# Routing of the third group spread over the attention, its last batch placed between expert loads, and shorter runs of gathers

## What was changed

- Routing of group 2 (tiles 0 to 15 after the attention, batches 0 to 7) is advanced from attention step 72 (batch 9) on, a little at a time; the statistics wait for the attention's sums only as far as they need. Half of its scaled rows (the second choice, k = 1) are made by VectorE into another buffer (`rows_vector`), the other half by ScalarE as before; their stores are issued in another order.
- The round of steps after batch 15 is gone from the attention; the last batch's normalisation, turn and projection and the gate's logits of batches 14 and 15 become side programs (`ending_tensor`, `ending_scalar`, `ending_vector`) between loads 46 to 49. These four loads (`BESIDE`) use another PSUM bank for the tail of the hidden columns, and the routing of group 3 begins four loads later.
- GpSimd: each load's gathers of group 1 wait until those of the load before have landed; gathers out of groups 0 and 1 during the attention go a pair at a time (`alone`). The tables of gathers change: 5 instead of 12 and 9 are issued ahead of the first load of a stage.

```diff
-        def norm_stats(eng, h, tiles, mean):
+        def norm_stats(eng, h, tiles, mean, added=0):
             for t in range(0, TH, 4):
+                wait(eng, s_add, min(added, 1) * (h * TH + t + 4) // 2)
...
-            for i in range(KT):
+            for i in range(TH if g == 2 else KT):
...
+        def rows_vector(eng):
+            eng.wait_ge(s_coef, 2 * 3)
+            eng.wait_ge(s_comb, GC * HALVES)
+            for t in range(TH):
+                eng.tensor_scalar(rows[:, 1, t, :], X[:, t, :], factor[:, 1, t:t + 1], offset[:, 1, t:t + 1],
+                                  ALU.mult, ALU.add).then_inc(s_xv, 1)
+                if t % 4 == 3:
+                    yield
...
             for i in range(g * NL, (g + 1) * NL):
                 _, l, w, row = load_of(i)
                 wait(eng, s_xt, i - XR + 1)
+                if NL < i < HALVES * NL:
+                    eng.wait_ge(s_xe[(i - 1) % XR], landed(i - 1))
...
+        def alone(eng, g, n):
+            if n % TOP_K == 0 and n > 0:
+                per = KT // GC
+                eng.wait_ge(s_gath[g % HALVES][(n - 1) // per], 16 * (per * (g // HALVES) + (n - 1) % per + 1))
...
+        def tail_bank(i):
+            return PS[7] if HALVES * NL <= i < HALVES * NL + BESIDE else PS[6]
...
         def attention_tensor(eng, side, ticks):
-            for n in range(-1, BATCH + 1):
+            for n in range(-1, BATCH):
...
+        def ending_tensor(eng):
+            values(eng, BATCH - 1, PAIRS // 2 - 1)
+            turn_raw(eng, BATCH - 2)
+            yield
+            gate_raw(eng, BATCH - 2)
+            yield
+            eng.wait_ge(s_lge, BATCH + 1)
+            turn_values(eng, BATCH, 0)
+            yield
+            turn_values(eng, BATCH, 1)
+            yield
+            turn_out(eng, BATCH)
+            yield
+            project(eng, BATCH)
+            yield
+            turn_raw(eng, BATCH - 1)
+            yield
+            gate_raw(eng, BATCH - 1)
+            yield
...
-            outs = expert_gpsimd(pool, 0, 1, 12, spread((0, 14, 2)),
-                                 spread((16, NL + 3, 2), (NL + 6, NL + 14, 1), (NL + 14, NL + 20, 2)),
+            outs = expert_gpsimd(pool, 0, 5, spread((0, 17, 2)),
+                                 spread((18, NL + 3, 2), (NL + 3, NL + 6, 1), (NL + 6, NL + 10, 1), (NL + 10, NL + 20, 2)),
...
-                wait(pool, s_exp2, PAIRS * (3, PAIRS)[n // (KT // 2)] + 2 * (n % (KT // 2)))
+                wait(pool, s_exp2, PAIRS * (2, PAIRS)[n // (KT // 2)] + 2 * (n % (KT // 2)))
+                alone(pool, 1, n)
...
-            outs = expert_gpsimd(pool, 2, 9, 8, spread((0, 2, 3), (2, 15, 2)),
+            outs = expert_gpsimd(pool, 2, 5, spread((0, 17, 2)),
...
-            attention_scalar(act, side, spans((116, 116, 17), (121, 121, 23), (122, 127, 2), (128, 135, 3)))
+            attention_scalar(act, side, spans((103, 103, 17), (113, 113, 23), (114, 119, 1), (120, 123, 2), (124, 124, 1)))
...
-            attention_tensor(pe, side, spans((120, 120, 39), (126, 126, 33), (128, 128, 2)))
-            turn_raw(pe, BATCH - 1)
-            gate_raw(pe, BATCH - 1)
+            attention_tensor(pe, side, spans((115, 115, 39), (122, 122, 33), (123, 125, 1)))
             for _ in side:
                 pass
-            pe.wait_ge(s_exp2, 2 * PAIRS * BATCH)
-            pe.wait_ge(s_ove, 2 * BATCH)
-            pe.wait_ge(s_add, BATCH)
-            pe.wait_ge(s_lge, BATCH + 2)
-            expert_tensor(pe, HALVES * NL, 2 * HALVES * NL, (route_tensor(pe, 3), by_load(2, TENSOR), 3 * NL - 2))
+            ending = ending_tensor(pe)
+            next(ending)
+            expert_tensor(pe, HALVES * NL, 2 * HALVES * NL,
+                          (route_tensor(pe, 3), by_load(2, BESIDE * (0,) + TENSOR), 3 * NL - 2),
+                          (ending, by_load(2, (1, 1, 1)), -1), between=((ending, by_load(2, (1, 1, 1, 1)), -1),))
...
-                             (side, spans((104, 105, 1), (107, 107, 1), (110, 110, 1), (112, 113, 1), (115, 115, 16), (117, 117, 2), (118, 118, 4),
-                                          (119, 119, 3), (120, 120, 15), (121, 121, 3), (122, 122, 4), (123, 123, 3), (124, 125, 1),
-                                          (126, 126, 2), (127, 127, 19), (130, 130, 1)), PAIRS * (BATCH + 1) - 1))
+                             (side, spans((72, 73, 1), (80, 81, 1), (88, 89, 1), (96, 96, 3), (97, 97, 1), (101, 101, 12),
+                                     (104, 106, 2), (108, 111, 1), (112, 112, 14), (116, 116, 1), (117, 119, 2),
+                                     (120, 120, 3), (121, 121, 2), (122, 123, 1), (124, 124, 2), (126, 126, 18)), None),
+                             (rows_vector(dve), spans((113, 114, 1), (115, 115, 2)), None))
...
-                          (second, by_load(2, VECTOR), 3 * NL - 2),
+                          (second, by_load(2, (1, 1, 1, 3, 16) + VECTOR[1:]), 3 * NL - 2),
```

More of the change, by code:

```diff
@@ L33 @@
 LEAD = 5
+BESIDE = 4
 KT = TOP_K * TH
@@ L203, in build @@
         s_slot, s_expert, s_lgread = sem("s_slot"), sem("s_expert"), sem("s_lgread")
-        s_coef = sem("s_coef")
+        s_coef, s_xv = sem("s_coef"), sem("s_xv")
         s_xn = [sem(f"s_xn{c}") for c in range(RG)]
@@ L287, in tiles_of_chunks, with route_norm @@
             return slice(chunks[0] * TH // GC, (chunks[-1] + 1) * TH // GC)
-        def route_norm(eng, n, h):
-            yield from norm_stats(eng, h, X[:, h * TH:(h + 1) * TH, :], mean[h][:])
+        def route_norm(eng, n, h, added=0):
+            yield from norm_stats(eng, h, X[:, h * TH:(h + 1) * TH, :], mean[h][:], added)
             yield from norm_root(eng, n, h, slice(0, TH), rstd[h][:])
@@ L340, in route_vector @@
             over_k = lambda a: a[h][:].unsqueeze(1).to_broadcast([P, TOP_K, TH])
-            wait(eng, s_xr, KT * g)
+            wait(eng, s_xr, rows_made(g))
+            wait(eng, s_xv, TH * int(g == 3))
             eng.tensor_tensor(factor[:], coef[:], over_k(rstd), ALU.mult).then_inc(s_coef, 1)
@@ L487, in route_scalar, with rows_made, first_rows_sync, last_rows_sync @@
                 if t % 4 == 3 and h == 1:
-                    eng.wait_ge(s_xr, KT * g + i + 1)
-                    rows_store(eng, h, i)
+                    eng.wait_ge(s_xr, rows_made(g) + i + 1)
+                    rows_store(eng, h, i, xn)
                 yield
-        def rows_sync(eng, g):
-            for i in range(3, KT, 4):
-                eng.wait_ge(s_xr, KT * g + i + 1)
-                rows_store(eng, g % HALVES, i)
-        def rows_store(eng, h, i):
+        def rows_made(g):
+            return KT * g - TH * int(g == 3)
+        def rows_vector(eng):
[6 more added lines that the diff above has]
+                    yield
+        def first_rows_sync(eng):
+            for i in range(3, KT, 4):
+                eng.wait_ge(s_xr, i + 1)
+                rows_store(eng, 0, i, xn)
+        def last_rows_sync(eng):
+            for k, c in ((1, 0), (1, 1), (0, 0), (1, 2), (1, 3), (0, 1), (0, 2), (0, 3)):
+                if k == 0:
+                    eng.wait_ge(s_xr, rows_made(2) + 4 * c + 4)
+                    rows_store(eng, 0, 4 * c + 3, xn)
+                else:
+                    eng.wait_ge(s_xv, 4 * c + 4)
+                    rows_store(eng, 0, TH + 4 * c + 3, rows[:, 1])
+        def rows_store(eng, h, i, made):
             t = i % TH
             eng.dma_start(routed_rows[h].rearrange("(t p) d -> p t d", p=P)[:, i - 3:i + 1, :],
-                          xn[:, t - 3:t + 1, :]).then_inc(s_xn[t // 4], 16)
+                          made[:, t - 3:t + 1, :]).then_inc(s_xn[t // 4], 16)
         def root_gpsimd(eng, n, h, t=slice(0, TH)):
@@ L620, in up @@
                 wait(eng, s_hidtail, i)
+                if i == HALVES * NL:
+                    eng.wait_ge(s_lgread, 2 * 3)
+                if i == HALVES * NL + BESIDE:
+                    eng.wait_ge(s_lge, 2 + BATCH)
                 for k in range(2):
-                    done = eng.matmul(PS[6][0:HT, k * n:(k + 1) * n],
+                    done = eng.matmul(tail_bank(i)[0:HT, k * n:(k + 1) * n],
                                       WR[:, r, (k + 1) * HIDDEN - HT:(k + 1) * HIDDEN], x, start=True, stop=True)
@@ L625, in up @@
                 wait(eng, s_hid, i - 1)
+                if i == HALVES * NL + 1:
+                    eng.wait_ge(s_ove, 2 * BATCH)
                 for c in range(HC - 1):
@@ L672, in expert_scalar @@
                     eng.wait_ge(s_tail, i + 1)
-                    eng.activation(act1[0:HT, i % 2, 2 * n:3 * n], PS[6][0:HT, 0:n], ACT.Silu).then_inc(s_acttail, 1)
+                    eng.activation(act1[0:HT, i % 2, 2 * n:3 * n], tail_bank(i)[0:HT, 0:n], ACT.Silu).then_inc(s_acttail, 1)
                 if i + 1 < last:
@@ L691, in expert_vector @@
                 wait(eng, s_y, i - 1)
-                eng.tensor_tensor(hidT[0:HT, i % 2, 2 * n:3 * n], PS[6][0:HT, n:2 * n], act1[0:HT, i % 2, 2 * n:3 * n],
```

(122 more changed lines are left out.)

## The program it belongs to

```python
x = x + 0.5 * ffn(layernorm(x))
x = x + attn(layernorm(x))      # 16 heads of 8, 256 x 256 scores per batch and head
x = x + 0.5 * ffn(layernorm(x))

def ffn(x):                     # 8 experts, top 2, hidden 352
    scores = softmax(x @ gate_w.T)
    sel = top_k(scores + expert_bias, 2)
    # each token's row, times its score, goes to both of its experts e
    h = silu(xe @ w1[e]) * (xe @ w3[e])
    return scatter_add(h @ w2[e])
```

## Baseline

| what | value |
|---|---|
| median of 3 runs | 769.71 us (769.31 to 771.06) |
| the profiled execution's own time | 770.72 us |
| its span | 768.9 us |
| TensorE busy (matmul) | 622.7 us, 81% |
| VectorE busy | 442.3 us, 58% |
| ScalarE busy | 395.7 us, 51% |
| GpSimd busy | 302.7 us, 39% |
| mean granted TensorE clock | 0.929 of full speed |

### Its profile

One profiled execution on the slowest core, in us unless ns is written; L12 is line 12 of the kernel. 1 busy time (PEld: TensorE's weight loads), 2 busy tenths in 40 slices (PEclk: granted clock), 3 DMA queues, 4 the chain that ended last, 5 costly groups with the idle time before them and its releaser, 6 DMA issues.

```text
span 768.9 us, 14744 instructions
## 1 busy us (share of the span) xinstructions
PE 622.7 (81%) x4966; PEld 469.3 (61%) x4966; DVE 442.3 (58%) x1147; ACT 395.7 (51%) x926; POOL 302.7 (39%) x313
## 2 busy tenths in 40 slices
PE   5259999999988789799889998875799999999200
PEld 5247898999866345455445554444599989999200
DVE  4846742225455899888988889874275322233111
ACT  0524655444423467678767787674447544444000
POOL 6057523665433226152000000102754177765474
PEclk9999999999999689999999999985799999999755
DMA  7255888887982544535334433015479788887332
GB/s 251 69 180 153 243 245 225 220 241 204 286 226 74 157 119 137 159 106 146 98 103 142 131 112 100 3 42 169 108 210 272 213 239 233 253 227 217 103 79 62
DMA packets 116298, 126.02 MB, mean 164 GB/s; under 512 B 12480, under 2 KB 99008, under 8 KB 115968
## 3 DMA queue, kind: packets, MB, share of 16 engines
q1 hardware_dynamic: 98256, 100.15, 43.7%
q0 software_dynamic: 9088, 18.63, 9.7%
q10 hardware_dynamic: 8880, 6.30, 2.5%
HBM read 89.37 MB, written 35.39 MB: 162 GB/s over the span
## 4 chain that ended last, share of the span: by engine, by line
PE 55%; DVE 19%; ACT 6%; issue 6%; DMA 5%; POOL 5%; SPq 2%; POOLq 0%; ACTq 0%; DVEq 0%
PE banks L639 12%; PE banks L617 9%; PE banks L627 8%; PE banks L622 8%; DVE mx L770 8%; PE banks L961 5%; POOL rows L555 4%; ACT PT L975 2%; PE banks L607 2%; PE banks L465 2%; DMA xe<-routed_rows,idx 2%; PE banks L934 2%; ACT oT L1018 2%; DMA X<-in_x 1%; DVE resid L757 1%
## 5 line engine op out<-in xcount | busy, mean ns | idle before, releaser
L535 POOL DMA_INDIRECT xe<-routed_rows,idx x156 | 150.9, 967 | 196.9 <-PE banks L607 95.5
L770 DVE TENSOR_REDUCE mx<-banks 128x2 f32<-128x512 f32 x256 | 163.5, 683 | 11.5 <-PE banks L936 10.6
L975 ACT ACTIVATE PT<-banks 128x512 f32<-128x512 f32 x256 | 140.6, 602 | 38.6 <-PE banks L947 36.4
L555 POOL DMA_INDIRECT rows<-slots_out,slot x128 | 123.5, 965 | 77.6 <-issue 26.2
L692 DVE TENSOR_TENSOR hidT<-banks,act 96x256 f32<-96x256 f32 (+1 forms) x92 | 34.9, 380 | 200.3 <-ACT act L673 200.2
L639 PE MATMUL banks<-WR,hidT 128*128 128x128 f32 x936 | 119.8, 275 | 0.6 <-ACT ye L682 0.6
L639 PEld LDWEIGHTS banks<-WR,hidT 128*128 128x128 f32 x936 | 111.9, 191 | 3.1 <-issue 1.0
L617 PE MATMUL banks<-xeT,WR 128*128 128x256 f32 (+1 forms) x368 | 88.1, 362 | 7.9 <-issue 3.7
L506 POOL TENSOR_TENSOR rough<-var,half_power 128x16 f32<-128x16 f32 (+2 forms) x10 | 19.2, 1920 | 183.1 <-DVE var L258 183.1
L627 PE MATMUL banks<-xeT,WR 128*128 128x256 f32 (+1 forms) x368 | 84.4, 352 | 0.0
L622 PE MATMUL banks<-xeT,WR 128*96 128x256 f32 (+1 forms) x368 | 84.3, 352 | 0.0
(11 more groups left out here) (155 smaller groups left out, 870.8 us busy)
## 6 DMA issues: line engine op xcount, KB each, us to landing
WR<-in_experts SPq DMA_DIRECT2D x92, 544.0 KB
stacks<-split SPq DMA_DIRECT2D x32, 384.0 KB
slots_out<-ye SPq DMA_DIRECT2D x156, 64.0 KB
QS<-stacks SPq DMA_DIRECT2D x64, 112.0 KB
KS<-stacks SPq DMA_DIRECT2D x64, 112.0 KB
routed_rows<-xn SPq DMA_DIRECT2D x16, 256.0 KB, 2.3
routed_rows<-xn ACTq DMA_DIRECT2D x16, 256.0 KB, 5.7
xe<-routed_rows,idx POOLq DMA_INDIRECT x156, 4.4
```

The lines of the kernel that those rows point to most:

```text
L535: eng.indirect_dma_start(xe[:, i % XR, a, :], None, routed_rows[h], bass.IndirectOffsetOnAxis(ap=idx[h][:, tile:tile + 1], axis=0))\
L555: eng.indirect_dma_start(rows[:, k, t, :], None, slots_out[h], bass.IndirectOffsetOnAxis(ap=slot[h][:, k, t:t + 1], axis=0))\
L770: eng.tensor_reduce(mx[:, :, e, pair], maxima_bank(f)[:, :].rearrange("p (q n) -> p q n", q=2), AX.X, ALU.max).then_inc(s_max, 1)
L975: eng.activation(PT[:, u % 4, 1 - k].rearrange("p t n -> p (t n)"), PS[f % 3], ACT.Exp, scale=scale).then_inc(s_exp2, 1)
```

## Expected

The prediction saw one serial chain as the bound between attention and second expert stage, VectorE limiting until the maxima end. First load 17 us earlier plus 3, less about 5 and 1, gave 14 to 15 us: 755.5 us, between 747 and 764.

## Timing with the edit

Slower: a run takes 4.4% more time than it did.

| | before | after |
|---|---|---|
| median | 771.03 us (10 runs) | 807.46 us (10 runs) |
| ratio after to before | | 1.0443, 95% interval 1.0403 to 1.0483 |
| profiled execution: own time, span | 770.72, 768.9 us | 806.58, 804.8 us |
| TensorE busy | 622.7 us | 630.9 us |
| mean granted clock | 0.929 | 0.918 |

A forecast was written before the change was run, and what follows sets the result against it.

The forecast's parts named there:

- priced as covered: First expert stage, second half: 5.4 us a load for issue and landing against some 4.2 us taken, mostly covered by lead.
- five loads' lead: First expert stage: fetches run five loads ahead, which covers most of 5.4 us a load against some 4.2 us.
- The way to a slower end that the forecast named: First expert stage: landings near 6.6 us make 22 loads cost 7.6 us each, TensorE waits about 55 us, about 790 us; slower 0.10.
- the forecast's sum: Whole kernel: first load 17 us earlier, about 3 us given back, against about 5 and 1 us; 14 to 15 us saved.
- the forecast's end at 496 us: Attention on VectorE: about 9 us of small routing operations come in, so the maxima end near 496 instead of about 487 us.
- 5 forecast: Start of the second expert stage: attention ends near 519, rows, indices and most of the gather beside it, first load near 524.
- 5 us of projection steps between the loads: Second expert stage: the last batch's projection and gate steps between the first loads cost about 5 us.
- 1 us of later routing: Second expert stage: the later second routing costs about 1 us.
- 3 us of slow first loads given back: Second expert stage: with TensorE's idle stretch shorter, the slow first loads give back about 3 us more.
- The mis-sized term: Attention after the maxima: thirteen steps, 26 exponentials of 0.60 us, 16 rows and copies; ScalarE needs some 24 us, ending near 519.

## Review

### Why the prediction was wrong

The forecast was 755.5 us, 14 to 15 us less than before; the kernel took 807.5 us. The main cause is GpSimd's new wait, which fetches a load's rows in the second half of the first expert stage only after those of the load before have landed. Put alone into the kernel before, it took that from 771.5 to 807.7 us; taken out of the changed kernel, it brought that back to 773.9 us; with two loads allowed under way, the changed kernel took 778.3 us.

- **The landing wait was priced as covered; this is the step that failed.** The forecast set 5.4 us a load (a landing of 4.4 us and one issue) against 4.2 us for TensorE, let five loads' lead cover most of it, and put nothing into the sum. The period was 5.85 us a load where the queue blocked (five loads from 149.3 to 178.5 us); most loads have two tiles and take two gathers, 6.3 to 6.7 us, and the forecast counted one. TensorE's own pace there was 3.5 us a load (six loads in 21.0 us of the kernel before); 4.2 us is the average over the whole stage (46 loads in some 191 us), and it is slower towards the end. So a load lost 2.35 us, not 1.2. And GpSimd does more than fetch rows: the results' gathers that stand behind the blocked fetches in its program came at 181 us, where they came at 155 us before and at 157 us with the wait taken out. VectorE then stood 16.2 us (26.8 us with the wait alone) in a sum of gathered results, ahead of the gate products that TensorE needed. TensorE waited 12.5 us for rows and 9.3 us for a gate product (9.0 and 20.0 us with the wait alone).
- **A third cost was not in the forecast at all: the clock.** Behind these waits TensorE's granted clock was 0.80 from 160 to 200 us, where it was 1.00 before, and the stage's matmuls kept it busy 193.4 us instead of 183.5. The first stage ended 30.3 us later: some 20 us of more idle time and 10 us of slower matmuls.
- **The way to a slower end that the forecast named was the right place.** It said that landings near 6.6 us would make TensorE wait some 55 us in the first stage, and gave a slower end little weight (0.10). Its figures do not fit its own result: 55 us of waiting less a gain of 14 to 15 us gives some 810 us, not the 790 us that it wrote. The loss did come from there, though the fetches landed in 4.0 us at the median between 160 and 280 us; no slow landing was needed.
- **The pair waits for the gathers out were not in the sum at all.** These let GpSimd gather a pair of results in the attention only after the pair before has landed. Taken out together with the landing wait, they gave 765.7 us, where the kernel without the landing wait alone took 773.9 us: 8 us. With them VectorE stood 9.8 us in one piece in the attention for results that came in late, and VectorE, busy 225 of 261 us there in the changed kernel, is the limit.
- **The routing's move was right in kind, too large in size.** With GpSimd's tables put back and both new waits left out, so that only the routing and the last batch were moved, the kernel took 765.5 against 771.5 us, 6 us less, where the forecast's sum had 14 to 15. Three of its terms held in that run. The VectorE work moved into the attention made the stretch up to the last maximum 6.1 us longer, where the forecast's end at 496 us means 7 (the last maximum of all ended at 489.1 us before; the 487 us of the forecast is the last one on the chain of waits). The gather ran beside the attention: the first load came 4.5 us after the last exponential, 5 forecast, 22.1 before. The second expert stage was 3.3 us longer; the forecast had 3 (5 us of projection steps between the loads and 1 us of later routing, less 3 us of slow first loads given back), but only the sum of these was measured. The mis-sized term is the rest of the attention behind the last maximum. The forecast made it some 24 us from ScalarE's work, so that the attention would end near 519 us as before; it took 32.0 us and ended at 526.3 (29.9 us before). ScalarE was busy only 21.5 of the 32 us; TensorE was busy all of the time from 510 to 520 us, at a granted clock of 0.52, with the index matmuls among the last batch's work. This is read from the trace; no run shows what these steps take at the full clock or without those matmuls.
- **The smaller lead and the new tables of gathers** cost nothing that can be seen: 765.7 us with them, 765.5 us without.

### What to carry to other kernels

A wait for a transfer's landing on the engine that issues transfers turns latency into a period: compare issue plus landing with the pace of the consumer in that very stretch, not with a stage's average, and if it is longer, let two be under way. Then ask what else stands behind the wait in that engine's program, and which other engine waits for that: here the results behind the throttled rows cost TensorE 9.3 us beside the 12.5 us for the rows themselves, and 20.0 beside 9.0 us with the wait alone. Count also what an idle TensorE loses in clock afterwards (10 of the 30 us here). When a change joins several parts, price each part as if it came alone, for a sound gain in one (6 us here) says nothing of the others (a loss of 36 us alone and of 8 us). And the work of one engine is not the length of a stretch: here 21.5 us of ScalarE's work filled a stretch of 32 us, in which TensorE was full at half its clock for 10 us.

### What the runs showed of the hardware

In the changed kernel GpSimd's gathers in, of 64 KB each, took 0.95 us on the engine at the median, but 2.5 to 7.1 us from issue to landing. On the chains of waits ahead of the second stage's first load the landing took 6.8 us before, 6.9 us in the changed kernel and 6.1 us with GpSimd's old tables. The Trainium skill (Perfetto Trace Analysis, DMA Instruction — SWDGE (GPSIMD)) says that the profiled end of such an instruction is the end of descriptor generation, not of the movement; the traces agree in so far as the rows landed later than that end in every case, 2.5 us from the issue at the least against 0.95 us. The Trainium skill (DMA: Bandwidth & Descriptors, Anatomy of one DMA — SWDGE (gpsimd) path) fits a transfer as about 2.0 us plus bytes by 436 GB/s, an estimate of 2.15 us for 64 KB by that page; the least landing here, 2.5 us, comes near, but the median of the changed kernel, 5.0 us, does not, so the measured landings decide.

The landing wait did not make the landings of the gathers in faster over the whole run: the median was 4.4 us before, 5.1 us with the wait put alone into that kernel, 5.0 us in the changed kernel and 5.1 us in the changed kernel without the wait. With GpSimd's old tables and the moved routing it was 3.6 us.

TensorE's granted clock fell where the engine had stood: in the changed kernel it was 1.00 from 140 to 160 us, with TensorE busy 20.0 of 20 us, and 0.68 from 180 to 200 us, with TensorE busy 7.4 of 20 us; from 200 to 220 us, with 19.5 of 20 us busy, it was back at 0.98. Its two levels are 1.2 and 2.4 GHz; 0.68 is a mix of the two.
